# The first two score units from unsplit f32 keys and queries, and one mask conversion on another engine

## What was changed

Units 0 and 1 (keys 0 to 255, queries 0 to 255) take their scores from f32 copies: `exact` holds key and query of piece 0 with their bias, and `alone` holds the key four times, each time with the rows of the other heads multiplied by 0. High part and remainder of piece 0 are then made from `exact`. The key of piece 0 is spread into its stack after those of the other pieces; that stack is first read by the unit that starts the second quarter. Chunk 7 of `see_t` is converted by ScalarE instead of GpSimd. The order of work of all engines is another one, behind the units too. Left out of the diff are semaphores and the lines that follow from the new form of `SPREADS`.

```diff
-SPREADS = ((0, (0, 1)), (0, (2, 3)), (1, (0, 1)), (1, (2, 3)), (2, (0,)), (2, (1,)), (2, (2,)), (2, (3,)))
-QUERY_SPREADS = 2
+SPREADS = {"spread_key": ((1, (0, 1)), (1, (2, 3)), (2, (0,)), (2, (1,)), (2, (2,)), (2, (3,)), (0, (0, 1)), (0, (2, 3))),
+           "spread_query": ((0, (0, 1)), (0, (2, 3)))}
+DIRECT = 2
...
-SEE_T_BY = "spspspsp"
+SEE_T_BY = "spspspss"
...
     "tensor": """
-        warm*13 turn_x warm*2 key query warm*1 turn_x spread_key*2 spread_query*2 query key scores value turn_x scores
-        spread_key value spread_key attend key attend scores*2 spread_key*4 query value scores*2 attend*2 scores*2
-        attend weights attend scores*2 attend*2 bias_row scores attend scores attend scores*2 attend*2 scores project
-        scores attend*2 scores attend scores attend scores attend scores attend scores*2 project attend scores attend
-        scores attend scores turn_z scores attend*2 scores attend scores attend*2 scores*2 attend project attend turn_z
-        scores attend to_row scores to_row attend wh attend wh attend project flip_last warm*1 turn_z flip warm*2
-        to_row warm*1 flip wh warm*2 flip turn_z flip_last warm*2 flip*2 flip_last warm*1 flip warm*1 flip warm*2 flip
-        flip_last to_row warm*4 wh warm*11 base_row near_row warm*14 share*2 near_row base_row share*18
+        warm*15 turn_x warm*3 key warm*1 turn_x warm*1 query key warm*1 value warm*1 turn_x spread_query scores
+        spread_query key spread_key scores spread_key query value query spread_key attend*2 scores spread_key scores
+        spread_key*2 weights value spread_key scores*2 attend*2 scores attend scores spread_key attend scores*2
+        attend*2 bias_row scores attend scores attend scores*2 attend*2 scores*2 project attend*2 scores*2 attend*2
+        scores attend scores attend scores*2 project attend scores*2 attend scores*2 attend*3 scores attend turn_z
+        attend scores attend*2 scores project scores attend turn_z scores to_row scores attend*2 to_row attend wh
+        attend wh flip turn_z flip to_row warm*1 project flip_last flip warm*2 flip_last flip warm*2 wh warm*2
+        flip_last warm*1 flip flip_last turn_z warm*1 flip to_row flip warm*1 flip warm*2 wh warm*8 base_row warm*2
+        near_row warm*5 share*2 base_row share near_row share*17
         """,
     "scalar": """
-        rstd_x turn_x rstd_x key rstd_x query turn_x spread_key see_t spread_query query key exp value exp value turn_x
-        spread_key see_t key log inverse exp spread_key exp spread_key see_t query exp value exp log inverse exp*2
-        weights log inverse exp*2 log inverse exp*2 log exp inverse exp log inverse exp see_t exp log inverse exp*2 log
-        rstd_y exp inverse exp log exp*2 inverse rstd_z exp log inverse exp*3 log inverse rstd_y exp log inverse rstd_z
-        exp turn_z exp log inverse exp log inverse turn_z exp to_row rstd_y exp to_row log wh inverse wh log inverse
-        rstd_z turn_z rstd_y to_row flip_last rstd_z wh turn_z flip_last*3 wh base_row gat_exp*5 base_row gat_exp*5
-        below gat_exp*3 below gat_exp*3 below*2
+        rstd_x*2 turn_x rstd_x exact key turn_x exact query key turn_x spread_query see_t value exp key spread_key exp
+        query value spread_key query log inverse exp*2 spread_key see_t value exp spread_key exp log inverse exp
+        weights exp log inverse exp*2 log inverse exp*2 log exp inverse exp log inverse exp see_t exp log inverse exp*2
+        log rstd_y exp inverse exp log exp inverse exp*3 log rstd_y inverse exp rstd_z exp log inverse exp log see_t
+        inverse turn_z exp log inverse exp rstd_z see_t exp turn_z rstd_y log exp inverse to_row exp to_row log rstd_z
+        wh inverse log wh turn_z inverse to_row flip_last rstd_y flip_last rstd_z flip_last wh turn_z flip_last wh
+        base_row gat_exp*5 base_row gat_exp*5 below gat_exp below gat_exp*5 below*2
         """,
     "vector": """
-        stats_x norm_x stats_x*2 norm_x key cap query cap spread_key spread_query key query clip cap clip spread_key
-        cap key cap gather clip spread_key*2 cap*2 clip query clip cap clip gather clip*2 gather clip*2 gather clip
-        bias_row clip*2 gather clip plus_bias gather plus_bias res clip stats_y plus_bias clip gather clip*2 x1 clip
-        gather clip stats_z clip*2 gather norm_z res clip stats_y gather clip*3 x1 gather stats_z clip norm_z gather
-        clip*2 res gather stats_y clip*2 x1 gather clip gather stats_z gather norm_z res stats_y x1 stats_z peaks
-        norm_z peaks*12 row_shift peaks*3 leaky*2 hide leaky row_shift leaky*2 hide leaky*5 hide leaky*3 gat_inverse
-        leaky hide leaky gat_inverse leaky hide above*2 gat_inverse out above out gat_inverse with_x1 out above with_x1
-        out
+        heads stats_x norm_x stats_x*2 norm_x cap alone*4 query key*2 cap*3 clip key spread_query spread_key clip query
+        cap*2 query gather spread_key clip spread_key clip cap*2 clip*2 gather clip spread_key clip gather clip*4
+        bias_row gather clip gather plus_bias*2 gather clip res clip*2 stats_y gather clip*2 x1 clip gather clip
+        stats_z clip res gather stats_y clip*2 x1 clip gather clip*2 norm_z gather stats_z clip gather plus_bias clip
+        gather clip res norm_z stats_y clip x1 stats_z clip gather clip norm_z gather*2 peaks*2 res stats_y x1 stats_z
+        peaks norm_z peaks*9 row_shift peaks*4 leaky*2 hide leaky row_shift leaky*2 hide leaky*5 hide leaky*3
+        gat_inverse leaky gat_inverse leaky above leaky hide*2 above out gat_inverse out above gat_inverse with_x1 out
+        above with_x1 out
         """,
     "pool": """
-        norm_x see_t diagonal_t add see_t plus_beta add*2 see_t add diagonal_t add plus_beta add diagonal_t add
-        plus_beta diagonal_t add diagonal_t add see_t diagonal_t*2 add diagonal_t add hide*11 with_x1*2
+        norm_x diagonal_t see_t*2 add see_t plus_beta*2 add diagonal_t add*2 diagonal_t add*4 diagonal_t*2 add
+        diagonal_t*2 plus_beta add diagonal_t add hide*11 with_x1*2
         """,
 }
...
+        exact = sb("exact", [P, 2, PAIR * P])
+        alone = sb("alone", [P, HEADS, PAIR * P])
+        head_of = sb("head_of", [P, HEADS])
...
                 elif name == "key" or name == "query":
                     parts, bias, high = (key_parts, bias_k, key_high) if name == "key" else (query_parts, bias_q, query_high)
+                    if k == 0:
+                        wait_read(act, name, 0)
+                        nc.scalar.copy(parts[:, 0, tokens(0)], exact[:, int(name == "query"), :]).then_inc(high, 1)
+                        continue
                     act.wait_ge(w_loaded, 16)
                     nc.scalar.activation(parts[:, 0, tokens(k)], of_piece(name, k), ACT.Identity, bias=bias
                                          ).then_inc(high, 1)
+                elif name == "exact":
+                    of, bias = ("query", bias_q) if k else ("key", bias_k)
+                    act.wait_ge(w_loaded, 16)
+                    wait_written(act, of, 0)
+                    nc.scalar.activation(exact[:, k, :], of_piece(of, 0), ACT.Identity, bias=bias).then_inc(read_of(of, 0), 1)
...
                     dve.wait_ge(high, k + 1)
+                    if k == 0:
+                        nc.vector.tensor_tensor(parts[:, 1, tokens(0)], exact[:, int(name == "query"), :],
+                                                parts[:, 0, tokens(0)].bitcast(F32), ALU.subtract
+                                                ).then_inc(key_low if name == "key" else query_low, 1)
+                        continue
                     nc.vector.scalar_tensor_tensor(out=parts[:, 1, tokens(k)], in0=of_piece(name, k), scalar=bias,
                                                    in1=parts[:, 0, tokens(k)].bitcast(F32), op0=ALU.add, op1=ALU.subtract
                                                    ).then_inc(read_of(name, k), 1)
+                elif name == "heads":
+                    nc.vector.tensor_reduce(head_of[:, :], by_head, mybir.AxisListType.X, ALU.add).then_inc(head_of_made, 1)
+                elif name == "alone":
+                    dve.wait_ge(head_of_made, 1)
+                    wait_read(dve, "key", 0)
+                    nc.vector.tensor_scalar(alone[:, k, :], exact[:, 0, :], head_of[:, k:k + 1], None, ALU.mult
+                                            ).then_inc(alone_made, 1)
...
+                    p, heads = SPREADS[name][k]
                     pe.wait_ge(spreads_made, len(SPREAD_SLOTS))
-                    wait_read(pe, "key" if name == "spread_key" else "query", p)
+                    if p == 0:
+                        pe.wait_ge(key_low if name == "spread_key" else query_low, 1)
+                    else:
+                        wait_read(pe, "key" if name == "spread_key" else "query", p)
...
                 elif name == "scores":
 
                     c, q = k % CHUNKS, k // CHUNKS
```

(25 more changed lines are left out.)

## The computation

```python
h = relu(layernorm(x))
q, k, v = (h @ W.T + b, split into 4 heads)              # W, b of q, k, v
s = clip(q @ k.T / sqrt(32), -10, 10)                    # scores of each head
s = where(adj == 0, -10, s)
for each chunk of 128 keys:                              # softmax within a chunk
    ctx += softmax(s[:, chunk]) @ v[chunk]
x = x + layernorm(ctx @ Wo.T + bo + h) * gamma + beta
h = relu(layernorm(x))
wh = h @ W_gat
e = leaky_relu((wh @ a1)[:, None] + (wh @ a2)[None, :], 0.2)
x = x + elu(softmax(where(adj > 0 or i == j, e, -inf)) @ wh)
```

## Baseline

| what | value |
|---|---|
| median of three runs | 132.19 us |
| the profiled execution's own time | 131.2 us |
| its span on the slowest core (core 5) | 129.5 us |
| spans of the 8 cores | 128.2 to 129.5 us |
| granted TensorE clock, mean of a core | 0.991 to 1.0 of full |
| TensorE products busy | 118.5 us (91%) |
| VectorE busy | 107.7 us (83%) |
| ScalarE busy | 91.4 us (71%) |
| GpSimd busy | 57.2 us (44%) |

### Its profile

How to read it: one execution, slowest core, us unless ns; L and a number is a source line. 1 busy time by engine, 2 the same in 40 slices (tenths; PEclk the granted TensorE clock), 3 DMA queues, 4 the chain that set the end, 5 groups by cost and what they waited for, 6 DMA issues and landing times. The chain is left out here.

```text
span 129.5 us, 2783 instructions; the slowest of 8 cores (128.2 to 129.5 us)
## 1 busy us (share of the span) xinstructions
PE 118.5 (91%) x1002; PEld 84.6 (65%) x1002; DVE 107.7 (83%) x238; ACT 91.4 (71%) x158; POOL 57.2 (44%) x57
## 2 busy tenths in 40 slices
PE   6978999999999999989999899979799998989850
PEld 6967846745555654464644645568679998879740
DVE  6569698989496999988799787839999799899682
ACT  3148998999888999987898878545512144769760
POOL 5008940004999355060365792720000074999500
PEclk9999999999999999999999999999999999999999
DMA  3999999229900000000000000000000000000022
GB/s 83 182 305 308 306 327 251 47 69 130 131 4 0 5 0 0 0 0 5 0 0 5 3 0 0 3 0 5 3 0 5 0 0 0 3 5 0 0 81 81
DMA packets 3470, 7.59 MB, mean 59 GB/s; under 512 B 384, under 2 KB 1664, under 8 KB 3456
## 3 DMA queue, kind: packets, MB, share of 16 engines
q1 hardware_dynamic: 3312, 7.28, 22.8%
q10 hardware_dynamic: 144, 0.13, 0.4%
HBM read 5.31 MB, written 0.52 MB: 45 GB/s over the span
## 5 line engine op out<-in xcount | busy, mean ns | idle before, releaser
L454 POOL TENSOR_TENSOR gathered<-gathered,scaled 128x512 f32<-128x512 f32 x11 | 15.5, 1413 | 34.6 <-DVE scaled L666 34.5
L648 DVE SCALAR_TENSOR_TENSOR probs<-score,cap 128x1024 f32<-128x1024 f32 x20 | 24.2, 1220 | 6.6 <-ACT score L526 6.6
L870 PE MATMUL score<-query_stack,key_stack 128*128 128x256 f32 x128 | 24.6, 319 | 0.1
L870 PEld LDWEIGHTS score<-query_stack,key_stack 128*128 128x128 f32 x128 | 18.7, 190 | 8.1 <-issue 3.7
L471 POOL TENSOR_TENSOR adj_raw<-adj_raw,see_t 128x512 f32<-128x512 f32 x11 | 14.0, 1295 | 21.3 <-DVE adj_raw L752 21.3
L526 ACT ACTIVATE score<-score,bound 128x1024 f32<-128x1024 f32 x20 | 21.5, 1083 | 2.6 <-PE score L870 2.5
L914 PE MATMUL work<-probs,value 128*32 128x256 f32 x256 | 19.9, 385 | 0.1
L967 PE MATMUL score<-wh,adj_raw 128*128 128x130 f32 x128 | 16.7, 283 | 1.6 <-ACT adj_raw L559 1.4
L967 PEld LDWEIGHTS score<-wh,adj_raw 128*128 128x128 f32 x128 | 15.2, 190 | 3.1 <-ACT adj_raw L559 2.4
L910 PE MATMUL work<-probs,ones 128*32 128x512 f32 x128 | 16.9, 601 | 0.0
L559 ACT ACTIVATE adj_raw<-adj_raw,wh 128x512 f32<-128x512 f32 x16 | 11.0, 716 | 6.1 <-DVE adj_raw L758 4.6
(11 more groups left out here) (116 smaller groups left out, 189.9 us busy)
## 6 DMA issues: line engine op xcount, KB each, us to landing
adj_raw<-adj_t SPq DMA_DIRECT2D x8, 512.0 KB, 12.3
query_stack<-query_parts SPq DMA_DIRECT2D x4, 256.0 KB, 6.5
query_stack<-query_parts SPq DMA_DIRECT2D x4, 128.0 KB, 7.4
out<-gat_above SPq DMA_DIRECT2D x4, 128.0 KB, 1.8
w_in<-weights SPq DMA_DIRECT2D x1, 449.0 KB, 9.5
x_in<-x SPq DMA_DIRECT2D x1, 384.0 KB, 6.2
w_in<-weights ACTq DMA_DIRECT2D x1, 129.5 KB, 3.1
x_in<-x SPq DMA_DIRECT2D x1, 128.0 KB, 3.0
```

Of the source, the lines that this page charges most:

```text
L454: nc.gpsimd.tensor_tensor(gathered[:, q % 2], gathered[:, q % 2], scaled[:, k % 2], ALU.add).then_inc(added, 1)
L648: nc.vector.scalar_tensor_tensor(out=probs[:, k % KEPT], in0=score[:, k % 2], scalar=LOW_OF_HIGH, in1=caps, op0=ALU.max, op1=ALU.min).then ...
L870: last = nc.tensor.matmul(score[:, k % 2, h, :], key_stack[:, h, c * P:(c + 1) * P], query_stack[:, h, of_quarter(q)], start=h % 2 == 0 or ...
```

## Measured

The changed kernel took 137.61 us (median of four runs, 136.52 to 139.16) against 132.24 us, 5.4 us more.

The account below looks back on a forecast made before the run. It took the opening's chain to the first exponential as the bound, its shift largely carried to the end by three busy engines; 0.6 - 0.7 - 0.65 = -0.75 us from 132.19 us gave about 131.4 us, range 129.4 to 133.4.

Parts of the forecast that it names:

- the first scores were to come about 0.9 us earlier: Opening: with both key spreads of piece 0 and their casts off the path, first scores start about 0.9 us earlier.
- two inverse spreads ahead of the second transform of x: Opening, ScalarE: the second transform of x waits behind two inverse spreads; no separate size given.
- the opening's sum of +0.6 us: Opening: first scores start 0.9 us earlier but end 0.6 us later; moved spreads only postponed; net +0.6 us.
- The price of an f32 unit: Scores of units 0 and 1: four f32 products about 2.2 us against 0.71 us, 1.5 us more per unit.
- The tail up to the first leaky step of the graph layer: Behind the units: earlier last residual and fewer warm-up products together return 1.35 us.
- The two peaks ahead of the last residual: Tail: two peaks of 0.95 us fill 0.74 us of idle time before the last residual: -0.7 us.
- Fewer warm-up products: Tail, before the row of bases: eleven warm-up products shrink to eight, three elevenths of 2.45 us: -0.65 us.
- The case named against the forecast: TensorE full until the eighth unit: 3 us of f32 products come whole, tail returns 1.35 us: 133.9 us; slower by over 1%: 0.22.
- The mask of chunk 7 on ScalarE: Mask conversion goes to ScalarE where it has gaps: about 0.

## Looking back

### Why the prediction was wrong

It said 131.4 us (129.4 to 133.4), a small gain; the kernel took 137.61 us. Times at a unit are the start of its exponential, in the mean of the cores unless said otherwise; a point is a hundredth of the time before.

- **The main cause is the direct scores of the first two units in the opening.** With the whole opening put back (stacked scores, old lists up to unit 7) and everything behind it as changed, the kernel took 133.81 us, 1.0124 of the kernel before, where the change stands at 1.0422: 3.0 of 4.2 points, 3.9 us. It is not the new order of the lists: with the direct scores kept and the lists up to unit 7 in the old order, the kernel took 136.79 us, again 1.0424, and on cores at the full clock in the opening the last unit was 3.6 us late in both orders.

- **Step that failed: the first scores were to come about 0.9 us earlier.** They came 0.9 us later (13.86 against 12.97 us). First, the key product already started 1.08 us late (8.56 against 7.48 us). The forecast saw two inverse spreads ahead of the second transform of x; in ScalarE's list they stand ahead of the first, and it put the wait at nothing. With the first transform put ahead of the second inverse spread the key product came 0.65 us forward, but the scores not at all, since GpSimd's part of the normalisation then came later and its transposes stand ahead of the scores. Second, from the key product to the scores it took 5.30 us instead of 5.49 us, 0.2 us less, where the sum needs 0.9 us. There the four masked copies were named and not priced. They took 2.56 us on VectorE (core 0): 919 and 1196 ns for the two beside GpSimd's normalisation of x, 341 and 340 ns for the two behind its end. In the run with the first transform ahead, four cores had GpSimd come later, and there the four copies took 1.14 us. The Trainium skill, "SBUF — State Buffer", section "SBUF: two separate sides", says that GpSimd and some operations of VectorE share a pair of ports that one of them holds for a whole instruction; these durations agree with that.

- **Step that failed: the opening's sum of +0.6 us.** The price of an f32 unit was about right, and a little high: 2.2 us forecast, 1.89 us measured, against 0.71 us. The Trainium skill, "FP8 and Floating Point Precision", section "TensorE Precision Notes", says that true FP32 takes four passes through the array. Four more f32 products of 256 columns added 1.73 us (3.62 less 1.89), 0.43 us each; eight fp32r products of 512 columns took 2.22 us before the change and four took 1.27 us after it, 0.24 us for each one more, which halves to 0.12 us for 256 columns. That is 3.6 times, so the trace nearly agrees. The error was to let slack take up the second unit. Between the scores of unit 0 and of unit 2 there was none: TensorE's products were busy for 6.54 of 6.62 us before, and showed no gap after (10.50 of 10.50 us, both on core 0). From unit 0 to unit 1 it became 3.53 instead of 1.36 us, because the unit itself is longer and other products stand between them on TensorE. The loss was 4.3 us at unit 1 and 3.8 us at unit 31.

- **What no single part gave back.** With the direct products in fp32r the kernel took 137.9 us (1.0435): ScalarE's mask conversion and value copy then held the first exponential. With that conversion moved into an idle gap it took 136.93 us (1.0439): then the f32 products held it. With both it took 136.51 us (1.0385), and VectorE's query cast, behind its first clip, held TensorE. With the direct scores in the old order of the lists, the fp32r type made unit 2 come 1.3 us earlier. Several chains of near equal length bound the opening, and what each is worth is settled only for these orders.

- **The tail up to the first leaky step of the graph layer: right direction, sizes off.** 1.35 us were forecast, 0.83 us came (from +3.82 to +2.99). The two peaks ahead of the last residual moved it 1.43 us later and took 1.75 us off what follows: 0.3 us, not 0.7. Fewer warm-up products were worth 0.2 us, not 0.65, because TensorE then waited 0.91 us for the row shift. A third, short peak moved behind the shift probably gave the rest; it was not tried alone.

- **Step that was missing: the end.** The forecast read the new lists only as far as the row of bases. Behind it the last two hides stand together, ScalarE waits 1.35 us for them, and TensorE 1.87 us; on four of eight cores the granted clock then fell to half in the last products, which cost those 1.4 us. With the old order of these last steps on VectorE and ScalarE put back alone, the kernel took 134.24 us against 131.19 us (1.0239): 1.8 points, 2.4 us. Together with the opening that is more than the whole loss (4.8 of 4.2 points), and the intervals are too wide to say what the rest of the new order is worth: with the opening put back, the first leaky step came 0.2 us earlier than before. The two were not put back together.

- **The case named against the forecast** (f32 products whole, 133.9 us) had the right place, but neither the later start nor the end. The mask of chunk 7 on ScalarE was put at about 0; it was not tried by itself.

### What to carry to other kernels

Price every step that a change puts ahead of the first result, the copies as well as the products, and carry the price through every unit it applies to: slack that is not seen in a row is not there. Where lists are in order, look at what stands ahead of the next needed step on each engine; two chains of equal length hide each other, and shortening one shows nothing. Read a new order of work to its end: a step moved late can idle TensorE just before its last products.

### What the runs showed of the hardware

- One and the same VectorE operation (128x256 f32, SBUF to SBUF) took 919 and 1196 ns while GpSimd worked on SBUF beside it, and 340 ns once GpSimd had ended (core 0 of the changed kernel).
- A wait of 1.87 us ahead of the last products was followed by a clock near half (0.57 from 124 to 128 us on core 0; the lower level is 1.2 of 2.4 GHz) on four of eight cores; the other four had dipped at about 110 us and kept the full clock at the end. With the old order at the end TensorE waited 0.49 us there, and no core's clock fell in these products. The same program thus meets the slow clock in different places on different cores, and the slowest core sets the time: in one run of the changed kernel core 3, at a granted clock of 0.973, took 2.3 us longer than the next (136.7 against 134.4 us).
